# Eight diffusion steps on pairs of batches, with inputs and row norms moved

## The chip, the cores and the metric

The kernel runs on one core of one Trainium2 chip. The time is the device time of that core in microseconds (us), the median of three runs. The core has TensorE (PE: products, and transposes, called turns here), VectorE (DVE), ScalarE (ACT), GpSimd (POOL), and SyncE (SP), which issues transfers. TensorE's clock has two levels, 1.2 and 2.4 GHz; the profile gives the granted one as a share of full speed.

## The reference, cut to what matters

Eight residual layers on x of 16 batches x 512 nodes x 128 channels, all f32. The change touches one, the diffusion layer (L3_gnn), which runs before the last one:

```python
x = x + L3_gnn(layernorm(x), adj, ...)
# L3_gnn:
h = einsum('bnd,ed->bne', x, fc_in_w) + fc_in_b
w_eff = w * clip(d, 0, 1) @ w.T
for _ in range(8):                                  # dt = 1/8
    ax = einsum('nm,bmd->bnd', adj, h)
    h = h + dt * (sigmoid(alpha)[:, None] * 0.5 * (ax - h) + h @ w_eff - h + x0)
```

## The kernel before, in words

The stages run one after the other, each in a block of its own; between blocks all engines meet and SyncE clears the stage's semaphores. The block of the diffusion stage is the function `diffusion`. Its weights are loaded, and `M` (four blocks of 128 x 512, the adjacency with alpha, dt and the -h terms folded in) and `w2` (dt times the effective weight) are made once on VectorE.

Then a hardware loop over 16 batches, and in it one over 8 steps. State `hT` is 128 channels x 512 nodes. One step: TensorE turns `hT` in four pieces into bank 3 (line 3443), starts the weight product `w2` x `hT` in bank 4 (3445), waits for ScalarE's copy of bank 3 to `h` (3466), and adds the four operator products `h` x `M` to bank 4 (3448). In f32 each product of 512 columns shows as two records in the profile (two passes), so the four operator products are "x8". VectorE then writes bank 4 + `x0` to `hT` (3508) and signals `state_ready`, which the next turn waits for. After eight steps `hT` is turned once more (3452) and added to `X`, the resident activations (3476).

The input of a batch comes from the helper `Normalised`: VectorE works out mean, variance, and normalised rows of the next batch at the start of the current one (`ln.vector`), ScalarE takes the root (`ln.root`, line 2621, queued ahead of its first step's copy). After the add to `X`, TensorE turns the rows (2615), ScalarE copies them to `xt` (2626), TensorE multiplies by `fcT` (3438), VectorE adds the bias to make `hT` (3480) and scales `xt` to `x0` (3502).

A semaphore wait stands in its engine's own queue in program order; there is no planner. `RowNorms`, which the attention stage uses and the change brings here, does the norms of all 16 batches ahead: `means` on VectorE in two halves, `squares` (64 operations with a sum each, one root) on ScalarE, `norms` on VectorE; `rows` then normalises one batch in four ScalarE operations:

```python
    def rows(self, act, b, out):
        for q in range(TQ):
            t = b * TQ + q
            last = act.activation(out[:, q * 128:(q + 1) * 128], self.G.X[:, t, :], ACT.Identity,
                                  scale=self.rs[:, t:t + 1], bias=self.nmr[:, t:t + 1])
```

The last stage (`Mixture`, lines 1278 to 1592) starts with the same kind of norms and is written out flat, without hardware loops.

Of the kernel before, what the change touches and what calls it, by code (L numbers as in the profile page):

```python
# [13 lines left out]
B = 16  # L14
# [3382 lines left out]

def diffusion(nc, C, G, W):


    STEPS = 8
    DT = 1.0 / STEPS
    with ExitStack() as ctx:
        sb, sem = C.scope(ctx, "l3g")
        P8 = C.psum
        ln = Normalised(nc, C, G, sb, sem)
        M = sb("M", [128, 4, N])
        alpha, car = sb("alpha", [1, N]), sb("alpha_row", [128, N])
        eye = sb("eye", [128, 4, 128])
        wT, wd, w2 = sb("wT", [128, D]), sb("wd", [128, D]), sb("w2", [128, D])  # L3410
        dcl, fcT, fcb = sb("d", [128, 1]), sb("fcT", [128, D]), sb("fcb", [128, 1])
        x0 = sb("x0", [128, TOK])
        hT = sb("hT", [128, TOK])
        h = sb("h", [128, TQ, D])
        loaded, alpha_ready, alpha_active, wd_ready, w2_ready, ready = (
            sem(n) for n in ("loaded", "alpha_ready", "alpha_active", "wd_ready", "w2_ready", "ready"))
        h0_ready, state_ready, turned, h_copied, stepped = (
            sem(n) for n in ("h0_ready", "state_ready", "turned", "h_copied", "stepped"))
        block = C.block(ctx)
        SN = STEPS + 1  # L3420

        @block.sync
        def _(sp):
            for dst, src in ((M[:, :, :], W["adjT"].rearrange("(b p) n -> p b n", p=128)), (alpha[:, :], W["alpha"]),
                             (wT[:, :], W["wT"]), (dcl[:, :], W["d"]), (fcT[:, :], W["fcT"]), (fcb[:, :], W["fcb"])):
                sp.dma_start(dst, src).then_inc(loaded, 16)

        @block.tensor
        def _(pe):
            pe.wait_ge(loaded, 16 * 6)  # L3430
            pe.matmul(P8[:, 0, :], C.ones[0:1, :], alpha[:, :], start=True, stop=True).then_inc(alpha_ready, 1)
            pe.wait_ge(wd_ready, 1)
            pe.matmul(P8[:, 1, 0:D], wd[:, :], wT[:, :], start=True, stop=True).then_inc(w2_ready, 1)
            pe.wait_ge(ready, 1)
            with pe.Fori(0, B) as b:
                ln.tensor(pe, b)
                pe.wait_ge(ln.xt_ready, b + 1)
                pe.matmul(P8[:, 2, :], fcT[:, :], ln.xt[:, :], start=True, stop=True).then_inc(h0_ready, 1)
                with pe.Fori(0, STEPS) as s:

                    pe.wait_ge(state_ready, b * SN + s + 1)
                    for q in range(TQ):
                        last = pe.transpose(P8[:, 3, q * 128:(q + 1) * 128], hT[:, q * 128:(q + 1) * 128], C.ident[:, :])
                    last.then_inc(turned, 1)
                    pe.matmul(P8[:, 4, :], w2[:, :], hT[:, :], start=True, stop=False)
                    pe.wait_ge(h_copied, b * STEPS + s + 1)
                    for m in range(4):
                        last = pe.matmul(P8[:, 4, :], h[:, m, :], M[:, m, :], start=False, stop=(m == 3))  # L3448
                    last.then_inc(stepped, 1)
                pe.wait_ge(state_ready, b * SN + SN)  # L3450
                for q in range(TQ):
                    last = pe.transpose(P8[:, 3, q * 128:(q + 1) * 128], hT[:, q * 128:(q + 1) * 128], C.ident[:, :])
                last.then_inc(turned, 1)

        @block.scalar
        def _(act):
            act.wait_ge(alpha_ready, 1)
            act.activation(car[:, :], P8[:, 0, :], ACT.Sigmoid).then_inc(alpha_active, 1)

            def batch(b, ahead):  # L3460
                ln.turned(act, b)
                if ahead:
                    ln.root(act, b + 1)
                with act.Fori(0, STEPS) as s:
                    act.wait_ge(turned, b * SN + s + 1)
                    act.copy(flat(h[:, :, :]), P8[:, 3, :]).then_inc(h_copied, 1)  # L3466

            ln.root(act, 0)
            with act.Fori(0, B - 1) as b:
                batch(b, True)  # L3470
            batch(B - 1, False)

        @block.vector
        def _(v):
            def tt(*a):
                v.tensor_tensor(*a)
                v.drain()

            def ts(*a):
                v.tensor_scalar(*a)  # L3480
                v.drain()

            v.wait_ge(loaded, 16 * 6)
            ts(dcl[:, :], dcl[:, :], 0.0, 1.0, ALU.max, ALU.min)
            v.tensor_scalar(wd[:, :], wT[:, :], dcl[:, :], None, ALU.mult).then_inc(wd_ready, 1)
            v.wait_ge(w2_ready, 1)
            ts(w2[:, :], P8[:, 1, 0:D], DT, None, ALU.mult)
            v.wait_ge(alpha_active, 1)
            ts(car[:, :], car[:, :], 0.5 * DT, None, ALU.mult)
            tt(M[:, :, :], M[:, :, :], car[:, :].unsqueeze(1).broadcast_to([128, 4, N]), ALU.mult)  # L3490
            for m in range(4):
                blk = slice(m * 128, (m + 1) * 128)
                ts(eye[:, m, :], car[:, blk], -1.0, 1.0 - DT, ALU.mult, ALU.add)
                tt(eye[:, m, :], eye[:, m, :], C.ident[:, :], ALU.mult)
                tt(M[:, m, blk], M[:, m, blk], eye[:, m, :], ALU.add)
            v.drain().then_inc(ready, 1)

            def batch(b, ahead):
                v.wait_ge(h0_ready, b + 1)
                ts(hT[:, :], P8[:, 2, :], fcb[:, :], None, ALU.add)  # L3500
                v.wait_ge(ln.xt_ready, b + 1)
                v.tensor_scalar(x0[:, :], ln.xt[:, :], DT, None, ALU.mult)
                v.drain().then_inc(state_ready, 1)
                if ahead:
                    ln.vector(v, b + 1)
                with v.Fori(0, STEPS) as s:
                    v.wait_ge(stepped, b * STEPS + s + 1)
                    v.tensor_tensor(hT[:, :], P8[:, 4, :], x0[:, :], ALU.add)  # L3508
                    v.drain().then_inc(state_ready, 1)
                v.wait_ge(turned, b * SN + SN)  # L3510
                x = ln.rows(b)
                tt(x, x, P8[:, 3, :].rearrange("p (q d) -> p q d", q=TQ), ALU.add)
                v.drain().then_inc(ln.added, 1)


            ln.vector(v, 0)
            v.drain().then_inc(ln.added, 1)
            with v.Fori(0, B - 1) as b:
                batch(b, True)
            batch(B - 1, False)  # L3520


def store(nc, C, G, out):
# [111 lines left out]
```

## Time and profile before

| | |
|---|---|
| median of 3 runs | 13266.88 us (13254.98 to 13276.74) |
| the profiled execution | 13254.49 us, span 13252.5 us |
| TensorE busy (matmul) | 8012.7 us, 60% of the span |
| VectorE busy | 7844.9 us, 59% |
| ScalarE busy | 3368.0 us, 25% |
| mean granted clock | 0.628 |

Busy is the share of the span in which an engine works; on the whole kernel it averages over stages with different limits. The diffusion stage takes about 0.95 ms of it, from 11778 to 12723 us. "idle <-X" in a row is the idle time of that engine just before, and X what ended it; DVEq is VectorE's queue (a semaphore after a drain).

### The profile page before, as it was taken

To read this page: it belongs to the slowest core of one execution; us is meant where nothing else is said; L and a number is where in the kernel's file an instruction comes from. 1 tells how busy PE (TensorE), PEld (TensorE's weight loads), DVE (VectorE), ACT (ScalarE), POOL (GpSimd) and SP (SyncE) were. 2 spreads that over 40 slices of the span, in tenths; PEclk is the share of its full clock that TensorE was granted. 3 is DMA by queue.
4 is the path that set the end of the run, shared out by engine and by line. 5 is a ranking of instruction groups with operands and counts; after the bars stand their busy time and mean duration, and the time that the engine had idled before them with its cause. 6 is when DMAs were issued, how large, how long until landed. Compare 5 with 4: busy or idle time off the path is not lost. (4 is left out here: it accounts for less than half of the span.)

```text
span 13252.5 us, 140692 instructions
## 1 busy us (share of the span) xinstructions
PE 8012.7 (60%) x29090; PEld 5299.6 (40%) x29096; DVE 7844.9 (59%) x33763; ACT 3368.0 (25%) x11099; POOL 517.1 (4%) x757
## 2 busy tenths in 40 slices
PE   6677777666555977403444442013678459878779
PEld 5666666666554653102222221012444334433332
DVE  6666666665567888877888887786335442221211
ACT  2222222232223555203333331000023221110033
POOL 0000000000001432100000000000000000000000
PEclk5555555555556988755555555556778765579978
DMA  0000000000000000000000000000000000000000
GB/s 20 0 1 0 1 0 0 1 1 1 1 1 14 1 1 0 0 13 2 1 1 1 1 1 1 0 0 0 13 3 0 4 3 0 0 4 0 0 3 13
DMA packets 38116, 35.31 MB, mean 3 GB/s; under 512 B 9996, under 2 KB 29786, under 8 KB 37213
## 3 DMA queue, kind: packets, MB, share of 16 engines
q1 hardware_dynamic: 37474, 29.01, 0.8%
q14 instruction: 515, 4.22, 0.1%
q8 instruction: 127, 2.08, 0.1%
HBM read 20.51 MB, written 8.48 MB: 2 GB/s over the span
## 5 line engine op out<-in xcount | busy, mean ns | idle before, releaser
L754 PE MATMUL banks<-st_sgn,st_add 128*128 128x384 bf16 x768 | 367.1, 478 | 1088.3 <-ACT st_sgn L792 1088.3
L268 PE MATMUL banks<-tri_pair_p,ones 128*128 128x1 f32 x1022 | 299.6, 362 | 1191.9 <-DVEq L434 1139.5
L792 ACT ACTIVATE st_sgn<-st_ring 128x384 bf16<-128x384 f32 x768 | 401.3, 523 | 1467.5 <-DVEq L948 1467.5
L415 DVE CUSTOM_DVE_ANT_0 tri_work<-banks,tri_row 128x512 f32<-128x512 f32 (+3 forms) x1279 | 654.2, 553 | 200.2 <-PE banks L211 124.1
L268 PEld LDWEIGHTS banks<-tri_pair_p,ones 128*128 128x128 f32 x1022 | 256.0, 311 | 1271.4 <-DVEq L434 1191.5
L241 PE MATMUL banks<-ident,tri_cur_hot 128*128 128x128 f32 x2558 | 722.5, 448 | 0.0
L2168 PE MATMUL banks<-ident,ZR 128*128 128x128 f32 x96 | 21.6, 419 | 1149.8 <-PEq L1195 672.1
L910 DVE SCALAR_TENSOR_TENSOR st_w<-st_x,st_d,st_ring 128x192 f32<-128x192 f32 (+1 forms) x1278 | 534.6, 418 | 179.8 <-issue 121.0
L754 PEld LDWEIGHTS banks<-st_sgn,st_add 128*128 128x128 bf16 x768 | 80.4, 105 | 1367.5 <-issue 1367.5
L241 PEld LDWEIGHTS banks<-ident,tri_cur_hot 128*128 128x128 f32 x2558 | 606.1, 333 | 0.0
L262 PEld LDWEIGHTS banks<-tri_ZU,tri_cur_hot 128*128 128x128 f32 x2398 | 568.9, 333 | 0.0
L262 PE MATMUL banks<-tri_ZU,tri_cur_hot 128*128 128x12 f32 (+14 forms) x2398 | 523.5, 350 | 0.0
L3448 PE MATMUL banks<-l3g_M,l3g_h 128*128 128x512 f32 x1024 | 498.7, 632 | 34.9 <-ACT l3g_h L3466 34.9
L2168 PEld LDWEIGHTS banks<-ident,ZR 128*128 128x128 f32 x96 | 19.6, 226 | 1150.4 <-issue 1150.4
L931 DVE SCALAR_TENSOR_TENSOR st_ring<-st_ring,st_e,st_w 128x192 f32<-128x192 f32 x1026 | 429.0, 418 | 80.5 <-issue 4.7
L3508 DVE TENSOR_TENSOR l3g_hT<-banks,l3g_x 128x512 f32<-128x512 f32 x128 | 88.6, 692 | 647.9 <-PE banks L3448 647.9
L327 ACT COPY tri_ZU<-tri_Z 128x4 f32<-128x4 f32 (+3 forms) x511 | 99.8, 195 | 1323.8 <-DVEq L468 1323.8
L319 ACT ACTIVATE tri_sc<-tri_ZU,tri_f 128x4 f32<-128x4 f32 (+3 forms) x511 | 151.8, 297 | 1052.7 <-DVEq L425 923.9
L1704 PE MATMUL banks<-leaf_h,UT 128*128 128x128 f32 (+3 forms) x1280 | 389.5, 420 | 26.1 <-POOLq L1798 25.4
L731 PE MATMUL banks<-st_same,st_add 128*128 128x192 bf16 x1536 | 402.0, 364 | 1.2 <-ACT st_same L795 1.2
L312 ACT COPY tri_row<-banks 128x256 f32<-128x256 f32 (+1 forms) x895 | 278.9, 312 | 382.0 <-PE banks L241 375.0
L3381 DVE TENSOR_TENSOR l2f_hm<-l2f_hc,banks 128x512 f32<-128x512 f32 x128 | 88.1, 688 | 478.3 <-ACT l2f_hc L3357 478.3
(1012 smaller groups left out, 20726.5 us busy)
## 6 DMA issues: line engine op xcount, KB each, us to landing
x<-X SPq DMA_DIRECT2D x1, 4096.0 KB, 15.9
out<-X SPq DMA_DIRECT2D x1, 4096.0 KB, 15.9
tri_adj_rows<-in_adj SPq DMA_DIRECT2D x1, 1024.0 KB, 5.9
tri_adj_cols<-in_adjT SPq DMA_DIRECT2D x1, 1024.0 KB, 8.1
U<-in_adjT SPq DMA_DIRECT2D x1, 1024.0 KB
UT<-in_l0g_WihT SPq DMA_DIRECT2D x1, 1024.0 KB
ZTP<-in_l0g_WhhT SPq DMA_DIRECT2D x1, 1024.0 KB
l2g_mask<-in_adj SPq DMA_DIRECT2D x1, 1024.0 KB, 5.1
```

What stands on the lines that cost most here:

```text
L241: last = pe.matmul(P8[:, bank, b * 128:(b + 1) * 128], wide(b), C.ident[:, :], start=True, stop=True)
L262: pe.matmul(P8[:, 6, 0:2 + 2 * j], wide(b), ZU[:, b, 0:2 + 2 * j], start=(b == ph), stop=(b == 3))
L268: pe.matmul(P_sum, C.ones[:, :], pair_p[:, :], start=True, stop=True).then_inc(p_summed, 1)
L312: last = act.copy(row[:, b0 * 128:b1 * 128], P8[:, bank, b0 * 128:b1 * 128])
L415: v.tensor_tensor_reduce(work[:, b, c:N], PA[:, b, c:N], row[:, c:N], 1.0, 0.0, ALU.mult, ALU.add, q4[:, b:b + 1])
L731: pe.matmul(counts[:, s, 0:W], add[:, kind, :], same[:, (t - 1) // 2 % 4, (t - 1) % 2, :], start=False, stop=False, skip_group_check=True)
L754: pe.matmul(sums(c), add[:, EACH, :], flat(sgn[:, c % 8, :, :]), start=True, stop=False, skip_group_check=True)
L792: act.activation(sgn[:, c % 8, :, :], ring[:, r:r + 2, :], ACT.Sign).then_inc(signed, 1)
L910: stt(w[lanes, :], x[lanes, slot, :, :].rearrange("p c j -> p (c j)"), dm[lanes, t:t + 1], p1[lanes, :], ALU.subtract, ALU.mult)
L931: stt(row(t)[lanes, :], p2[lanes, :], em[lanes, t:t + 1], w[lanes, :], ALU.mult, ALU.add)
L1704: last = pe.matmul(o, self.wih[:, p - 1, g * D:(g + 1) * D], self.h[s][:, k:nw * p:p], start=True, stop=(k == 0))
L3448: last = pe.matmul(P8[:, 4, :], h[:, m, :], M[:, m, :], start=False, stop=(m == 3))
```

## The change

Batches are taken in 8 pairs; each of the two streams has its own buffers, semaphores and four PSUM banks (4s to 4s+3), and every engine's program takes the streams in turn within a step. The hardware loops are written out flat. The order of TensorE within a step of a stream is turn, weight product, (in the fifth step: the next pair's input turn and its product by `fcT`), wait for the copy, operator products. `RowNorms` replaces `Normalised`; ScalarE normalises the next pair's rows in the third step. M and w2 are made as before, `w2` through bank 4. VectorE's program in the stage starts with `ln.means` and has `ln.norms` behind the making of M; ScalarE has `ln.squares` behind the sigmoid of alpha.

```diff
-        ln = Normalised(nc, C, G, sb, sem)
+        ln = RowNorms(C, G, sb, sem)
         M = sb("M", [128, 4, N])
         alpha, car = sb("alpha", [1, N]), sb("alpha_row", [128, N])
         eye = sb("eye", [128, 4, 128])
         wT, wd, w2 = sb("wT", [128, D]), sb("wd", [128, D]), sb("w2", [128, D])
         dcl, fcT, fcb = sb("d", [128, 1]), sb("fcT", [128, D]), sb("fcb", [128, 1])
-        x0 = sb("x0", [128, TOK])
-        hT = sb("hT", [128, TOK])
-        h = sb("h", [128, TQ, D])
+        xn, xt, x0, hT, h = ([sb(f"{n}{i}", [128, TOK]) for i in range(2)] for n in ("xn", "xt", "x0", "hT", "h"))
         loaded, alpha_ready, alpha_active, wd_ready, w2_ready, ready = (
             sem(n) for n in ("loaded", "alpha_ready", "alpha_active", "wd_ready", "w2_ready", "ready"))
-        h0_ready, state_ready, turned, h_copied, stepped = (
-            sem(n) for n in ("h0_ready", "state_ready", "turned", "h_copied", "stepped"))
+        xn_ready, xt_turned, xt_ready, h0_ready, x0_ready, state_ready, turned, h_copied, stepped, added = (
+            [sem(f"{n}{i}") for i in range(2)] for n in
+            ("xn_ready", "xt_turned", "xt_ready", "h0_ready", "x0_ready", "state_ready", "turned", "h_copied", "stepped",
+             "added"))
+        SN = STEPS + 1
+        HALF = B // 2
...
-            pe.matmul(P8[:, 1, 0:D], wd[:, :], wT[:, :], start=True, stop=True).then_inc(w2_ready, 1)
+            pe.matmul(P8[:, 4, 0:D], wd[:, :], wT[:, :], start=True, stop=True).then_inc(w2_ready, 1)
             pe.wait_ge(ready, 1)
-            with pe.Fori(0, B) as b:
-                ln.tensor(pe, b)
-                pe.wait_ge(ln.xt_ready, b + 1)
-                pe.matmul(P8[:, 2, :], fcT[:, :], ln.xt[:, :], start=True, stop=True).then_inc(h0_ready, 1)
-                with pe.Fori(0, STEPS) as s:
-                    pe.wait_ge(state_ready, b * SN + s + 1)
-                    for q in range(TQ):
-                        last = pe.transpose(P8[:, 3, q * 128:(q + 1) * 128], hT[:, q * 128:(q + 1) * 128], C.ident[:, :])
-                    last.then_inc(turned, 1)
-                    pe.matmul(P8[:, 4, :], w2[:, :], hT[:, :], start=True, stop=False)
-                    pe.wait_ge(h_copied, b * STEPS + s + 1)
-                    for m in range(4):
-                        last = pe.matmul(P8[:, 4, :], h[:, m, :], M[:, m, :], start=False, stop=(m == 3))
-                    last.then_inc(stepped, 1)
-                pe.wait_ge(state_ready, b * SN + SN)
+            def inputs(i, s):
+                pe.wait_ge(xn_ready[s], i + 1)
                 for q in range(TQ):
-                    last = pe.transpose(P8[:, 3, q * 128:(q + 1) * 128], hT[:, q * 128:(q + 1) * 128], C.ident[:, :])
-                last.then_inc(turned, 1)
+                    last = pe.transpose(P8[:, 4 * s, cols(q)], xn[s][:, cols(q)], C.ident[:, :])
+                last.then_inc(xt_turned[s], 1)
+                pe.wait_ge(xt_ready[s], i + 1)
+                pe.matmul(P8[:, 4 * s + 1, :], fcT[:, :], xt[s][:, :], start=True, stop=True).then_inc(h0_ready[s], 1)
+            def turn(s):
+                for q in range(TQ):
+                    last = pe.transpose(P8[:, 4 * s + 2, cols(q)], hT[s][:, cols(q)], C.ident[:, :])
+                last.then_inc(turned[s], 1)
+            for s in range(2):
+                inputs(0, s)
+            for i in range(HALF):
+                for n in range(STEPS):
+                    for s in range(2):
+                        pe.wait_ge(state_ready[s], i * SN + n + 1)
+                        if n == 0 and i:
+                            pe.wait_ge(added[s], i)
+                        turn(s)
+                        pe.matmul(P8[:, 4 * s + 3, :], w2[:, :], hT[s][:, :], start=True, stop=False)
+                        if n == 4 and i + 1 < HALF:
+                            inputs(i + 1, s)
+                        pe.wait_ge(h_copied[s], i * STEPS + n + 1)
+                        for k in range(4):
+                            last = pe.matmul(P8[:, 4 * s + 3, :], h[s][:, cols(k)], M[:, k, :], start=False, stop=(k == 3))
+                        last.then_inc(stepped[s], 1)
+                for s in range(2):
+                    pe.wait_ge(state_ready[s], i * SN + SN)
+                    turn(s)

         @block.scalar
         def _(act):
             act.wait_ge(alpha_ready, 1)
             act.activation(car[:, :], P8[:, 0, :], ACT.Sigmoid).then_inc(alpha_active, 1)
-            def batch(b, ahead):
-                ln.turned(act, b)
-                if ahead:
-                    ln.root(act, b + 1)
-                with act.Fori(0, STEPS) as s:
-                    act.wait_ge(turned, b * SN + s + 1)
-                    act.copy(flat(h[:, :, :]), P8[:, 3, :]).then_inc(h_copied, 1)
-            ln.root(act, 0)
-            with act.Fori(0, B - 1) as b:
-                batch(b, True)
-            batch(B - 1, False)
+            ln.squares(act, [xn[0], xn[1]])
+            act.wait_ge(ln.norms_ready, 1)
+            def normalised(i, s):
+                ln.rows(act, 2 * i + s, xn[s]).then_inc(xn_ready[s], 1)
+            def inputs(i, s):
+                act.wait_ge(xt_turned[s], i + 1)
+                if i:
+                    act.wait_ge(x0_ready[s], i)
+                act.copy(xt[s][:, :], P8[:, 4 * s, :]).then_inc(xt_ready[s], 1)
+            for s in range(2):
+                normalised(0, s)
+            for s in range(2):
+                inputs(0, s)
+            for i in range(HALF):
+                for n in range(STEPS):
+                    for s in range(2):
+                        act.wait_ge(turned[s], i * SN + n + 1)
+                        act.copy(h[s][:, :], P8[:, 4 * s + 2, :]).then_inc(h_copied[s], 1)
+                        if n == 2 and i + 1 < HALF:
+                            normalised(i + 1, s)
+                        if n == 4 and i + 1 < HALF:
+                            inputs(i + 1, s)

         @block.vector
         def _(v):
...
+            ln.means(v)
...
             v.drain().then_inc(ready, 1)
-            def batch(b, ahead):
-                v.wait_ge(h0_ready, b + 1)
-                ts(hT[:, :], P8[:, 2, :], fcb[:, :], None, ALU.add)
-                v.wait_ge(ln.xt_ready, b + 1)
-                v.tensor_scalar(x0[:, :], ln.xt[:, :], DT, None, ALU.mult)
-                v.drain().then_inc(state_ready, 1)
-                if ahead:
-                    ln.vector(v, b + 1)
-                with v.Fori(0, STEPS) as s:
-                    v.wait_ge(stepped, b * STEPS + s + 1)
-                    v.tensor_tensor(hT[:, :], P8[:, 4, :], x0[:, :], ALU.add)
-                    v.drain().then_inc(state_ready, 1)
-                v.wait_ge(turned, b * SN + SN)
-                x = ln.rows(b)
-                tt(x, x, P8[:, 3, :].rearrange("p (q d) -> p q d", q=TQ), ALU.add)
-                v.drain().then_inc(ln.added, 1)
-            ln.vector(v, 0)
-            v.drain().then_inc(ln.added, 1)
-            with v.Fori(0, B - 1) as b:
-                batch(b, True)
-            batch(B - 1, False)
+            ln.norms(v)
+            for i in range(HALF):
+                for s in range(2):
+                    v.wait_ge(h0_ready[s], i + 1)
+                    v.tensor_scalar(hT[s][:, :], P8[:, 4 * s + 1, :], fcb[:, :], None, ALU.add)
+                    v.tensor_scalar(x0[s][:, :], xt[s][:, :], DT, None, ALU.mult)
+                    v.drain().then_inc(state_ready[s], 1)
+                    v.drain().then_inc(x0_ready[s], 1)
+                for n in range(STEPS):
+                    for s in range(2):
+                        v.wait_ge(stepped[s], i * STEPS + n + 1)
+                        v.tensor_tensor(hT[s][:, :], P8[:, 4 * s + 3, :], x0[s][:, :], ALU.add)
+                        v.drain().then_inc(state_ready[s], 1)
+                for s in range(2):
+                    v.wait_ge(turned[s], i * SN + SN)
+                    t = (2 * i + s) * TQ
+                    x = flat(G.X[:, t:t + TQ, :])
+                    tt(x, x, P8[:, 4 * s + 2, :], ALU.add)
+                    v.drain().then_inc(added[s], 1)
```

## Rows read from the trace of the kernel before

**Rows 1.** Windows of three stages: busy us (count) by engine, TensorE's granted clock, DMA:
```profile
10930.00:11790.00 860.00, 762.66 (x1924) 359.02 (x1924) 182.22 (x384) 105.90 (x167) 0.00 (x0) 0.58 0.00 1
...
11797.00:12722.00 925.00, 733.78 (x1952) 308.07 (x1952) 190.25 (x365) 87.67 (x160) 0.00 (x0) 0.93 0.00 0
...
12818.00:13232.00 414.00, 412.41 (x862) 117.83 (x863) 64.96 (x96) 155.90 (x264) 0.00 (x0) 0.87 0.00 0
```
**Rows 2.** Groups by line of the diffusion stage: busy, mean ns, idle before:
```profile
L3508 DVE TENSOR_TENSOR l3g_hT<-banks,l3g_x 128x512 f32<-128x512 f32 x128 | 88.6, 692 | 647.9 <-PE banks L3448 647.9
```
**Rows 3.** Timeline: start, us, engine, line, operation; one steady step:
```profile
12047.88 0.66 PE L3443 MATMUL banks<-ident,l3g_hT 128*128 128x128 f32 x4 [0.81 <-DVEq L3509]
...
12048.38 1.02 PE L3445 MATMUL banks<-l3g_hT,l3g_w 128*128 128x512 f32 x2
...
12048.58 0.59 ACT L3466 COPY l3g_h<-banks 128x512 f32<-128x512 f32 x1 [5.26 <-PE banks L3443]
...
12049.21 0.30 PEld L3448 LDWEIGHTS banks<-l3g_M,l3g_h 128*128 128x128 f32 x2 [0.64 <-ACT l3g_h L3466]
...
12049.24 3.68 PE L3448 MATMUL banks<-l3g_M,l3g_h 128*128 128x512 f32 x8
...
12052.95 0.69 DVE L3508 TENSOR_TENSOR l3g_hT<-banks,l3g_x 128x512 f32<-128x512 f32 x1 [5.15 <-PE banks L3448]
```
**Rows 4.** Timeline, the boundary of two batches:
```profile
12088.02 0.69 DVE L3508 TENSOR_TENSOR l3g_hT<-banks,l3g_x 128x512 f32<-128x512 f32 x1 [5.16 <-PE banks L3448]
...
12088.80 0.66 PE L3452 MATMUL banks<-ident,l3g_hT 128*128 128x128 f32 x4 [0.81 <-DVEq L3509]
...
12089.62 0.69 DVE L3476 TENSOR_TENSOR X<-X,banks 128x512 f32 x1 [0.90 <-PE banks L3452]
...
12093.05 0.75 DVE L3480 TENSOR_SCALAR l3g_hT<-banks,l3g_fcb 128x512 f32<-128x512 f32 x1 [2.74 <-PE banks L3438]
...
12094.39 1.12 PE L3443 MATMUL banks<-ident,l3g_hT 128*128 128x128 f32 x4 [1.38 <-DVEq L3503]
```
**Rows 5.** Timeline of ScalarE, input copy of the first and the last batch:
```profile
11801.56 0.59 ACT L2626 COPY l3g_xt<-banks 128x512 f32<-128x512 f32 x1 [3.27 <-PE banks L2615]
...
12667.01 0.59 ACT L2626 COPY l3g_xt<-banks 128x512 f32<-128x512 f32 x1 [7.27 <-PE banks L2615]
```
**Rows 6.** Timeline, start of the diffusion stage:
```profile
11786.96 1.28 ACT L2621 ACT_TABLE_LOAD   x1
...
11805.65 1.11 PE L3443 MATMUL banks<-ident,l3g_hT 128*128 128x128 f32 x4 [1.38 <-DVEq L3503]
...
11810.21 6.66 PE L3448 MATMUL banks<-l3g_M,l3g_h 128*128 128x512 f32 x8 [1.74 <-ACT l3g_h L3466]
```
**Rows 7.** Timeline, start of the last stage:
```profile
12723.37 8.69 DVE L1278 TENSOR_REDUCE l3f_nmean<-X 128x64 f32<-128x8192 f32 x1 [1.62 <-PEq L57]
...
12732.40 0.40 ACT L1465 ACTIVATE l3f_xn<-X,l3f_nmean 128x128 f32<-128x128 f32 x1 [16.60 <-DVEq L1282]
...
12758.45 0.35 ACT L1468 ACTIVATE l3f_sd<-l3f_ssq,l3f_eps 128x64 f32<-128x64 f32 x1
...
12761.10 3.19 ACT L1474 ACTIVATE l3f_xn<-X,l3f_nmr,l3f_rs 128x128 f32<-128x128 f32 x8 [2.30 <-DVEq L1291]
```
**Rows 8.** Timeline, a dense stretch of the last stage:
```profile
13101.31 1.12 PE L1423 MATMUL banks<-l3f_work,l3f_w 128*128 128x512 f32 x2
...
13102.27 0.60 PE L1393 MATMUL banks<-ident,l3f_xn 128*128 128x128 f32 x4
...
13102.47 0.69 ACT L1541 ACTIVATE l3f_work<-banks,l3f_b 128x512 f32<-128x512 f32 x1 [1.19 <-PE banks L1423]
...
13102.71 1.02 PE L1438 MATMUL banks<-l3f_work,l3f_w 128*128 128x512 f32 x2
...
13103.66 1.12 PE L1444 MATMUL banks<-l3f_work,ident 5*128 5x512 f32 x2
...
13104.71 1.12 PE L1455 MATMUL banks<-l3f_work,l3f_w 64*128 64x512 f32 x2
```

More of the change, by code:

```diff
@@ L3411, in diffusion, with cols @@
         dcl, fcT, fcb = sb("d", [128, 1]), sb("fcT", [128, D]), sb("fcb", [128, 1])
-        x0 = sb("x0", [128, TOK])
-        hT = sb("hT", [128, TOK])
-        h = sb("h", [128, TQ, D])
+        xn, xt, x0, hT, h = ([sb(f"{n}{i}", [128, TOK]) for i in range(2)] for n in ("xn", "xt", "x0", "hT", "h"))
         loaded, alpha_ready, alpha_active, wd_ready, w2_ready, ready = (
             sem(n) for n in ("loaded", "alpha_ready", "alpha_active", "wd_ready", "w2_ready", "ready"))
-        h0_ready, state_ready, turned, h_copied, stepped = (
-            sem(n) for n in ("h0_ready", "state_ready", "turned", "h_copied", "stepped"))
+        xn_ready, xt_turned, xt_ready, h0_ready, x0_ready, state_ready, turned, h_copied, stepped, added = (
[4 more added lines that the diff above has]
+        HALF = B // 2
         block = C.block(ctx)
-        SN = STEPS + 1
+        def cols(i, w=128):
+            return slice(i * w, (i + 1) * w)
         @block.sync
@@ L3486, in _ @@
             v.wait_ge(w2_ready, 1)
-            ts(w2[:, :], P8[:, 1, 0:D], DT, None, ALU.mult)
+            ts(w2[:, :], P8[:, 4, 0:D], DT, None, ALU.mult)
             v.wait_ge(alpha_active, 1)
```

## The prediction

> **What bounds the kernel now.** I read four views, in this order. The windows by stage first: in the diffusion stage TensorE is busy 733.8 of 925.0 us at a mean granted clock of 0.93, while VectorE and ScalarE are busy 190 and 88 us [rows 1]. No engine is full, so the stage is bound by a chain. The groups by line then name it: VectorE's state addition idles 647.9 us before its 128 runs and every microsecond of that waits for the four operator products [rows 2]. The timeline of one steady step shows the loop closed: TensorE turns the state (12047.88), starts the weight product (12048.38), ScalarE copies the turned state (12048.58, 0.59 us), TensorE starts the operator products (12049.21), VectorE adds (12052.95) [rows 3], and 0.78 us after an addition starts the next turn follows (12088.02 to 12088.80 [rows 4]). Seven steps lie between the turns at 12047.88 and 12088.80 [rows 3, 4]: one step is 5.85 us. Only its last part leaves TensorE without work; the rest is TensorE's own pace. Last the boundary of two batches [rows 4] and the starts of the first and last batch: from 11801.56 to 12667.01 for 15 batches is 57.70 us a batch [rows 5]. Eight steps are 46.8 of that, so 10.9 us go at each boundary: add to X, turn the next input, its product, the hidden state, all in series, and a first step that is slowed by ScalarE's root (queued ahead of its copy) and by the clock. The four turns at 12094.39 take 1.12 us where those at 12088.80 take 0.66: the clock has dropped to its lower level, 1.2 GHz, during the thin stretch before [rows 4].
>
> **Two batches side by side: the step.** The sum is made for TensorE as a full engine: while VectorE adds for one stream, TensorE turns, multiplies and accumulates for the other. The instructions per batch and step do not change. Their pace without the stall is read in two pieces.
> (a) Turn to operator products. In the steady step it is 12049.21 - 12047.88 = 1.33 us, set by turn (0.70 to the copy's start), copy (0.59) and a semaphore [rows 3]. TensorE's own path is as long: 0.50 to the weight product and two passes of it, 0.86 which ends with the operator's first pass at 12049.24 [rows 3]. In a dense stretch of the last stage four turns take 0.44 to the next product rather than 0.50 [rows 8], so I take 1.31.
> (b) Operator products to the other stream's turn. The adder that waits for them starts 12052.95 - 12049.21 = 3.74 us after them. In the dense stretch the reader of a product starts 13102.47 - 13102.27 = 0.20 us after the turns queued behind that product [rows 8]. So the next turn starts 3.54 us after the products.
> A batch-step is 4.85 us instead of 5.85. Bounds: every pass at the bare 0.43 us pitch inside the eight ((3.68 - 0.69) / 7 [rows 3]), 3.43 + 0.86 + 0.44 for the turns, gives 4.73; the turns at 0.50 and 0.19 for a weight load ahead of the eight (a product behind a product comes after 1.05, 13103.66 to 13104.71, not 0.86 [rows 8]) gives 0.50 + 0.86 + 3.62 = 4.98. A pair of batches is 16 x 4.85 = 77.6 us. VectorE needs 0.69 and ScalarE 0.59 of each 4.85, so neither becomes late.
>
> **Weight product ahead of the operator.** It already stands ahead of the wait for the copy in the loop of before (12048.38 against 12049.21); per stream nothing moves, cost nothing. It goes on hiding the copy; without it the copy would cost about 0.9 us a batch-step.
>
> **Next inputs in the fifth step.** Per stream TensorE issues four turns and one 512-column product behind the weight product, and waits for ScalarE in between. From the turn of the step: turns of the input at 1.31, done 0.66 later and copied (0.59 + 0.06) by 2.65, product 0.86, operator products at 3.5 instead of 1.31: 2.2 us a stream, 4.4 a pair. Behind that wait stand this stream's operator products and the whole step of the other stream; VectorE and ScalarE then wait with them. Bounds: 1.3 (work alone, no wait) and 2.6 (all starts 0.2 later). ScalarE's normalising in the third step is four operations of 0.39 to 0.40 (8 take 3.19 [rows 7]), 1.6 us, issued behind a copy and 4.85 - 0.59 ahead of the next: hidden. If ScalarE were full it would cost 1.6 a batch. The added waits for `x0_ready` and `added` are for events 4 steps, and one instruction, old: nothing.
>
> **Boundary of a pair.** Time 0 is the end of TensorE's issue of stream 1's last products. Stream 0 is turned at 0. VectorE adds stream 1's state 0.20 to 0.89, turn at 0.97 (0.78 from add to turn, 12088.02 to 12088.80 [rows 4]). X of stream 0 is added at about 0.95 to 1.64; X of stream 1 starts 0.82 after its turn (12089.62 - 12088.80 [rows 4]), 1.80 to 2.49. From the hidden state's start to the turn it is 12094.39 - 12093.05 = 1.34, x0 included [rows 4]: first turn of the next pair at 3.85. Only the first stream's is exposed. A full pair with its inputs and boundary is 77.6 + 4.4 + 3.85 = 85.85 us, against 115.4 for two batches. Seven are 601.0; the last is 77.6 + 2.5 (to the last X) = 80.1. Clock at the boundary: a thin stretch from 12088.02 to 12094.39 dropped it before [rows 4]; this one is 3.85 with two turns in it. Bounds 0 and 3 us each (all eight passes low, 6.66 against 3.68 [rows 3, 6]); I take 0.7, 5 us for seven.
>
> **Row norms first.** Removed: 16 times the per-batch norm on VectorE, which lay beside TensorE except where ScalarE's root held the first copy. Added at the start, in series: ScalarE's table load ends at 11788.24 [rows 6]; 64 squares last as in the next stage, 12758.45 - 12732.40 = 26.05; root to first normalised rows 2.65; so rows start at 11816.9 [rows 7]. The 8.7 us of means on VectorE lie ahead of the squares, and push the preparing of M by about 10 us, to before 11816: hidden under the squares. Two streams' rows take 1.6 and 3.2 us, then TensorE does turns, waits for the copy, product, twice in its order, at the lower clock (turns 1.1, product 1.7): 11818.6, 11819.7, copy to 11820.75, 11822.5, and the second 11823.5, 11824.2, 11826. First turn at 11826.3 against 11805.65 [rows 6], so +20.7 us; bounds +16 and +25. Then the clock is low as it was in the first step of before, whose eight passes took 6.66 us instead of 3.68 [rows 3, 6]: +3.3 with the turns ahead of them.
>
> **Flat code instead of loops.** In the last stage, whose code is flat, TensorE is busy 412.4 of 414.0 us [rows 1], so at most 1.6 us of 414 can be code coming late, 2.6 for this stage; I take 0. The Trainium skill, Runtime: NRT & Kernel Launch, section Instruction fetch mechanics, says a taken branch can force a fetch of its target and that flat code is preferred; this trace shows steps of one 5.85 length to 0.01 around the branch, so it gives no gain here. By that rule a stall per turn of the loop would be saved; nothing in the sum rests on it. Twelve more semaphores are cleared at the end: 0.5 us, between 0 and the whole 1.62 us gap [rows 7].
>
> **The sum.** 11826.3 + 3.3 + 601.0 + 80.1 + 5 = 12515.7 for the last X, + 1.62 + 0.5 = 12517.8 for the start of the next stage, which was 12723.37 [rows 7]: 205.6 us less. The profiled execution took 13254.49 us with a span of 13252.5; it lies 12.4 us under the median of the runs shown, 13266.88, and at the low end of their spread. Against the median: 13266.88 - 205.6 = 13061 us. Its own range: pitch -17 to +17, clock -5 to +16, start -5 to +4, inputs -12 to +6, code +3, the clock's phase in the last stage and the runs' spread about +/-12; not all at once: 13035 to 13090.
>
> **Rivals.**
> A. Exposed weight loads. TensorE has real semaphore waits at each handover, and in the last stage a product behind a satisfied wait comes 1.05 us after the other, not 0.86 (13103.66 to 13104.71 [rows 8]). If weight product and operator each pay it, a batch-step is 0.50 + 1.05 + 3.62 = 5.17, +41 us: 13102. For it: the same engine and widths. Against it: within a group without a wait none is seen, and weight product follows turns without one.
> B. The clock swings. In the last stage TensorE is busy all the time and has 0.87 [rows 1]. At that level 128 x 4.85 becomes 128 x 5.57: +93, 13154. Against it: the low stretches there hold products of 5 and 64 rows; here all have 128, and steady steps run at 1.00. The Trainium skill, TensorE: Matmul & The Clock Gate, section A second HAM failure mode: psum-queue depth-cycling, warns that moving through banks with micro-idles makes the clock swing; two streams go through twice the banks. The trace so far does not bear that out: the idle of 0.8 us in every step of before left it high.
> C. Slower. The lower clock holds for the stage, as in the stage before it: busy 762.7 of 860.0 us and still 0.58 [rows 1]. Then 128 x 4.85 / 0.58 is 449 us more: 449 - 206 = +243, 13510. It decides from a mean clock of 1 / (1 + 206 / 621) = 0.75 down. Against it: the same instructions had 0.93.
> D. The streams do not overlap, because TensorE works in order and each wait holds both. Then the step stays 5.85 and only boundaries gain: +128 us, 13189. Against it: each stream's event is 4 us old when TensorE asks for it.
>
> **How the numbers follow.** Forecast 0.84, A 0.07, B 0.04, C 0.03, D 0.02. The likeliest gives 13061. Its own range holds it 9 times in 10, 0.76; reaching up to A adds what is needed: 13035 to 13120. A measurement can tell 0.2%, 27 us, from no change. Every case but C is faster by more; 0.96 faster, 0.01 within, 0.03 slower.
>
> **What would show it.** Copies of h alternate between streams every 4.8 to 4.9 us; VectorE's state addition comes 3.7 us after its products start; the fifth step is 2.2 us longer; 85 to 87 us a pair; TensorE idle under 4 us at a boundary and clock over 0.97 from the second step on; first turn near 11826; next stage near 12518. Pitches near 5.2 speak for A, a clock under 0.9 for B or C, 5.85 for D. A start later than 11835, or idle of TensorE inside steps, would make the sum wrong.

## The result, and the profile after

| | before | after |
|---|---|---|
| median | 13270.61 us (4 runs, 13254.98 to 13276.74) | 13059.4 us (4 runs, 13051.05 to 13060.89) |
| the profiled execution | 13254.49 us | 13060.56 us |
| diffusion stage, first table load to the next stage's reduction | 945.25 us | 731.26 us |
| ahead of it | 11778.12 us | 11792.82 us |
| last stage, from its reduction to the end of the span | 529.13 us | 534.52 us |

The ratio is 0.9841, with a 95% interval of 0.9824 to 0.9858: faster, by 1.6% or 211 us in the medians. The forecast was 13061 us. In the profiled executions the stage lost 214.0 us; the code around it, which is the same, took 14.7 and 5.4 us more in this execution.

Windows of the changed kernel, as in [rows 1] (stretch, length, busy time and count of TensorE, weight loads, VectorE, ScalarE, GpSimd, then the granted clock; the second line is the whole last stage):

```profile
11833.00:12522.00 689.00, 657.76 (x1952) 306.84 (x1952) 116.92 (x176) 107.39 (x205) 0.00 (x0) 0.99 0.00 0
12524.00:13058.00 534.00, 457.65 (x1056) 159.05 (x1056) 85.92 (x131) 221.84 (x500) 0.14 (x1) 0.79 0.03 10
```

TensorE is now busy 95% of the first stretch, from its first input turn to the end of the stage's work, and its clock is at the upper level for nearly all of it (0.99). Groups by line, where [rows 2] stood; the first line is the operator products of the kernel before:

```profile
L3448 PE MATMUL banks<-l3g_M,l3g_h 128*128 128x512 f32 x1024 | 498.7, 632 | 34.9 <-ACT l3g_h L3466 34.9
...
L3466 PE MATMUL banks<-l3g_M,l3g_h 128*128 128x512 f32 x1024 | 471.8, 603 | 0.0
L3538 DVE TENSOR_TENSOR l3g_hT<-banks,l3g_x 128x512 f32<-128x512 f32 x128 | 88.5, 692 | 560.0 <-PE banks L3466 560.0
```

TensorE never idles ahead of the operator products now; before it did for 34.9 us in all. VectorE still idles, but now behind a full engine. The timeline of one steady step of a stream, against [rows 3]:

```profile
12032.29 0.60 PE L3449 MATMUL banks<-ident,l3g_hT 128*128 128x128 f32 x4
12032.50 0.69 DVE L3538 TENSOR_TENSOR l3g_hT<-banks,l3g_x 128x512 f32<-128x512 f32 x1 [4.12 <-PE banks L3466]
12032.73 1.02 PE L3461 MATMUL banks<-l3g_hT,l3g_w 128*128 128x512 f32 x2
12032.93 0.58 ACT L3496 COPY l3g_h<-banks 128x512 f32<-128x512 f32 x1 [4.23 <-PE banks L3449]
12033.41 1.65 ACT L2799 ACTIVATE l3g_xn<-X,l3g_nmr,l3g_rs 128x128 f32<-128x128 f32 x4
12033.59 3.68 PE L3466 MATMUL banks<-l3g_M,l3g_h 128*128 128x512 f32 x8
12037.11 0.60 PE L3449 MATMUL banks<-ident,l3g_hT 128*128 128x128 f32 x4
```

VectorE's addition at 12032.50 is the other stream's. Turn, weight product, operator products and the next turn follow each other with no idle in brackets: 4.81 us. It is TensorE's pace: 0.44 + 0.86 + 3.52. ScalarE's four normalisings (third step) end long before its next copy.

The boundary of a pair, against [rows 4]:

```profile
11924.00 0.69 DVE L3538 TENSOR_TENSOR l3g_hT<-banks,l3g_x 128x512 f32<-128x512 f32 x1 [4.12 <-PE banks L3466]
11924.77 0.66 PE L3449 MATMUL banks<-ident,l3g_hT 128*128 128x128 f32 x4 [0.38 <-DVEq L3539]
11924.81 0.69 DVE L3505 TENSOR_TENSOR X<-X,banks 128x512 f32<-128x512 f32 x1
11925.67 0.69 DVE L3505 TENSOR_TENSOR X<-X,banks 128x512 f32<-128x512 f32 x1 [0.17 <-PE banks L3449]
11926.55 0.75 DVE L3531 TENSOR_SCALAR l3g_hT<-banks,l3g_fcb 128x512 f32<-128x512 f32 x1 [0.19 <-issue]
11927.22 0.42 DVE L3532 TENSOR_SCALAR l3g_x<-l3g_xt 128x512 f32<-128x512 f32 x1
11927.72 0.66 PE L3449 MATMUL banks<-ident,l3g_hT 128*128 128x128 f32 x4 [2.29 <-DVEq L3533]
```

The first stream's last turn starts at 11923.80. From 11924.00 to the next pair's first turn at 11927.72 VectorE has five pieces of work with gaps of at most 0.19 us between them (state, X, X, hidden state, x0), and TensorE idles 0.38 and then 2.29 us for it. The start, against [rows 6]:

```profile
11827.57 1.28 ACT L2784 ACT_TABLE_LOAD   x1
11828.86 0.35 ACT L2784 ACTIVATE l3g_sd<-l3g_ssq,l3g_eps 128x64 f32<-128x64 f32 x1
11831.43 3.19 ACT L2799 ACTIVATE l3g_xn<-X,l3g_nmr,l3g_rs 128x128 f32<-128x128 f32 x8 [2.22 <-DVEq L2794]
11840.61 1.06 PE L3449 MATMUL banks<-ident,l3g_hT 128*128 128x128 f32 x4
```

The stage begins at 11792.82, so the first turn comes after 47.8 us; it was 27.5 before.

### The profile page after: what moved, and what is told of

It reads as the page before. It is cut to its first block and busy times, and to the rows that moved or that the text cites. A ratio compares the mean times of both kernels' runs of the same rounds, so it can differ in the third digit from the quotient of the medians.

```text
span 13058.6 us, 138979 instructions
## 1 busy us (share of the span) xinstructions
PE 7951.3 (61%) x29090; PEld 5302.8 (41%) x29096; DVE 7778.7 (60%) x33583; ACT 3412.5 (26%) x11276; POOL 516.0 (4%) x757
## 5 line engine op out<-in xcount | busy, mean ns | idle before, releaser
L2168 PEld LDWEIGHTS banks<-ident,ZR 128*128 128x128 f32 x96 | 19.4, 223 | 1149.3 <-issue 1149.3
L3466 PE MATMUL banks<-l3g_M,l3g_h 128*128 128x512 f32 x1024 | 471.8, 603 | 0.0
```

Source lines behind the costliest of these rows:

```text
L3466: last = pe.matmul(P8[:, 4 * s + 3, :], h[s][:, cols(k)], M[:, k, :], start=False, stop=(k == 3))
```

## The experiments

"Stage" is the length as in the table. "Step" and "boundary" are distances between two of ScalarE's 128 copies of h. The stage differed by 2.7 us between two profiles of the changed kernel (last section of this part), while the rest of the same code varies: in the thirteen profiles the part ahead took 11777.6 to 11806.0 us, the last stage 516.9 to 542.4.

### Streams one after the other

```diff
-                for n in range(STEPS):
-                    for s in range(2):
+                for s in range(2):
+                    for n in range(STEPS):
```

> The changed kernel with its two loops over steps and streams exchanged: stream 0 runs its eight steps, then stream 1; buffers, flat code, row norms first, inputs in the fifth step stay. 'Stage' is the time from the diffusion block's first table load to the next stage's reduction: 945.3 us before, 731.3 after. My theory (the gain of the pairs is the handover of a step, 5.85 less 4.81): each of 128 steps goes back to 5.85, stage about 731 + 133 = 864. Rival (the gain comes from flat code, more buffers or the norms, not from the alternation): steps stay near 4.8, stage 731 to 750.

Stage 848.9 us. The steps are 5.84 to 5.85 again, but for the one that changes streams (4.81), the fifth ones with the inputs in them (8.00, again 1.03 more than the 6.97 of the changed kernel) and four first steps after a drop of the clock or the start (7.3 to 7.5). With flat code, double buffers and the norms first in place, the alternation is worth 848.9 - 731.3 = 117.7 us, 55% of the gain. It is less than the 133 expected, since only 14 of a pair's 16 distances go back: the change of streams and the boundary stay as they were; 8 x 14 x 1.04 is 116. The rival falls.

```profile
11879.43 0.69 DVE L3538 TENSOR_TENSOR l3g_hT<-banks,l3g_x 128x512 f32<-128x512 f32 x1 [5.16 <-PE banks L3466]
11880.21 0.66 PE L3449 MATMUL banks<-ident,l3g_hT 128*128 128x128 f32 x4 [0.81 <-DVEq L3539]
```

The 0.81 us in brackets, VectorE's addition seen from TensorE, is what the changed kernel's steps do not have.

### Weight product behind the wait

```diff
                         turn(s)
-                        pe.matmul(P8[:, 4 * s + 3, :], w2[:, :], hT[s][:, :], start=True, stop=False)
                         pe.wait_ge(h_copied[s], i * STEPS + n + 1)
+                        pe.matmul(P8[:, 4 * s + 3, :], w2[:, :], hT[s][:, :], start=True, stop=False)
```

> The changed kernel with the weight product behind the wait for ScalarE's copy, still ahead of the four operator products. Theory: it covers the copy also with two streams, since TensorE works in order; a step then lasts 1.27 to the copy's end, 0.86 and 3.54 = 5.67 us, stage 731 + 110 = 841. Rival: with two streams the copy is covered anyway, steps stay 4.81, stage 731 to 735.

Stage 840.3 us, steps 5.67, both as the theory has them; the fifth steps are 7.02, hardly longer than before the edit (6.97), since the inputs stand between turn and copy's use there.

```profile
12009.12 0.59 ACT L3496 COPY l3g_h<-banks 128x512 f32<-128x512 f32 x1 [5.08 <-PE banks L3449]
12009.76 1.12 PE L3464 MATMUL banks<-l3g_hT,l3g_w 128*128 128x512 f32 x2 [0.67 <-ACT l3g_h L3496]
```

TensorE idles 0.67 us for the copy in every step but the fifth. Here the second stream does not cover a wait that stands inside the first one's program; what stands between request and use does. So the place of the weight product is worth nearly as much as the alternation (109.0 us against 117.7); the loop of before had it already.

### Inputs behind the last turns

```diff
-                        if n == 4 and i + 1 < HALF:
-                            inputs(i + 1, s)
...
                     turn(s)
+                if i + 1 < HALF:
+                    for s in range(2):
+                        inputs(i + 1, s)
```

> The changed kernel with the next pair's inputs behind the last turns of a pair instead of in the fifth step. Theory 1: the two fifth steps lose their surplus of 2.16 us each, and at the boundary TensorE's 3.96 us hole takes most of the input work up; by the program order the next turn comes 6 us after the last products, so a pair gets 8.3 - 6.0 = 2.3 us shorter, stage about 715. Rival: the inputs are a chain (turn, copy, product, hidden state) that only the steps hide, the boundary grows by the whole of it twice, 8 us or more and the clock drops, stage 745 to 765.

Stage 711.8 us, 19.4 less than the changed kernel: theory 1, and a little more. The fifth steps are 4.81 instead of 6.97, the boundary's copies 10.76 us apart instead of 8.78; a pair gains 2 x 2.16 - 1.98 = 2.34, seven 16.4. The other 3 us are the clock, which does not drop at any boundary (1.00 from the second step on); the changed kernel's drop at the last one cost 2.9:

```profile
11836.00:12491.00 655.00, 641.71 (x1925) 297.85 (x1923) 114.44 (x172) 104.28 (x197) 0.00 (x0) 1.00 0.00 0
11991.78 0.66 PE L3449 MATMUL banks<-ident,l3g_hT 128*128 128x128 f32 x4 [0.38 <-DVEq L3541]
...
11992.27 0.60 PE L3442 MATMUL banks<-ident,l3g_xn 128*128 128x128 f32 x4
...
11993.54 1.12 PE L3445 MATMUL banks<-l3g_xt,l3g_fcT 128*128 128x512 f32 x2 [0.67 <-ACT l3g_xt L3487]
...
11996.74 0.60 PE L3449 MATMUL banks<-ident,l3g_hT 128*128 128x128 f32 x4
```

The first line is a window, the rest the timeline. Where the change put the inputs, each product and each wait for a copy was added to a full TensorE. Here the same instructions run while VectorE adds to X and TensorE had nothing to do.

### The loops written out flat, nothing else

```diff
-            with pe.Fori(0, B) as b:
+            for b in range(B):
...
-                with pe.Fori(0, STEPS) as s:
+                for s in range(STEPS):
```

The same on ScalarE and VectorE.

> The kernel before, with the hardware loops of the diffusion stage written out flat and nothing else. Theory: the loops' branches cost nothing on the chain, steps stay 5.85 and the stage 943 to 948. Rival (the rule on fetches after taken branches): each turn of a loop hides a stall, steps 5.7 or less, stage 925 or less.

Stage 928.3 us, 17 less than before, though steps are 5.84 to 5.85 in both. Neither expectation holds as it stood: the steps gain nothing, as the theory has it, but boundaries do. The shortest distance over a boundary was 14.54 us (7 of 15) and is 14.20 to 14.22 (8 of 15); and the first step of a batch, 5.8 where the clock is high and 7.5 to 8.9 where it is not, is short in 7 of 16 batches against 2 of 16 before. The boundaries add up to 7.4 us less, the first steps to 9.4.

```profile
11971.68 0.66 PE L3452 MATMUL banks<-ident,l3g_hT 128*128 128x128 f32 x4 [0.81 <-DVEq L3509]
11972.37 0.69 DVE L3476 TENSOR_TENSOR X<-X,banks 128x512 f32<-128x512 f32 x1 [0.78 <-PE banks L3452]
...
12202.94 0.66 PE L3443 MATMUL banks<-ident,l3g_hT 128*128 128x128 f32 x4 [1.38 <-DVEq L3503]
...
12206.52 0.21 ACT L2621 ACTIVATE l3g_ln_sd<-l3g_ln_var 128x4 f32<-128x4 f32 x1 [6.14 <-DVEq L2601]
12206.63 0.57 ACT L3466 COPY l3g_h<-banks 128x512 f32<-128x512 f32 x1
```

From the turn to the addition to X it is 0.69 us here and 0.82 in [rows 4]. That is 0.13 of the 0.33; the rest lies between the next batch's first turn, ScalarE's root and the copy behind it. The addition's place in X and its wait depend on the loop's counter, which may be why it starts later; no run separates it. So at most 5 us of the 17 (15 x 0.33) come from the boundary itself, and the rest goes with the clock. One profile of each kernel stands behind that part, and it may be partly chance. The Trainium skill (Runtime: NRT & Kernel Launch, Instruction fetch mechanics) says that a taken branch can stall on a fetch of its target, and that flat code is preferred. The outcome agrees, 17 us less; whether any of it is a fetch no run here shows, and the branch of a step costs nothing that can be seen.

The last three lines show what a boundary still holds: the first turn of a batch at 12202.94, and its copy only at 12206.63, behind the root at 12206.52.

### Row norms first, one stream

The kernel with one stream and flat loops, `RowNorms` instead of `Normalised`:

```diff
-                ln.turned(act, b)
-                if ahead:
-                    ln.root(act, b + 1)
+                act.wait_ge(ln.xt_turned, b + 1)
+                act.copy(ln.xt[:, :], P8[:, 7, :]).then_inc(ln.xt_ready, 1)
...
+                    if s == 2 and ahead:
+                        ln.rows(act, b + 1, ln.xn).then_inc(ln.xn_ready, 1)
```

> One stream as before, flat code, but with the row norms of all batches first and a batch's rows normalised on ScalarE in the third step of the one before. Stage 945.3 us before. Theory: the squares in series cost 20 us at the start, and each of 15 batches gains the stall of its first step (operator products 4.5 us after the turn instead of 1.3 in the trace of before) and some of the low clock, 2 to 3.2 us each: stage 917 to 935. Rival: the norms on VectorE were hidden anyway, so the stage only gets longer, 960 to 966.

Stage 914.9 us: 30.4 less than before, 13.4 less than with flat loops alone, 2 below the range of the theory. The first copy comes 46.8 us after the stage's start instead of 31.3: 15.5 lost. The first step's copy no longer stands behind the root and starts 0.69 us after its turn instead of 3.69 (lines above and below). A boundary at the high clock is so 11.27 instead of 14.20, but only one of the 15 stays high; in the other 14 the clock drops, with 12.68 and a first step of 6.87. All boundaries and first steps together give 29.0 back. The norms first pay, but only a little.

```profile
11896.86 0.66 PE L3453 MATMUL banks<-ident,l3g_hT 128*128 128x128 f32 x4 [1.39 <-DVEq L3517]
...
11897.55 0.59 ACT L3475 COPY l3g_h<-banks 128x512 f32<-128x512 f32 x1 [3.26 <-PE banks L3453]
```

With this run and the first one the gain can be laid out in one order: flat loops 17.0 us, norms first 13.4, second set of buffers with the inputs in the fifth step 914.9 - 848.9 = 66.0, alternation 117.7. The third part was given no run of its own; it is what lies between these two. In another order the parts could differ.

### Input turn and product in two steps

```diff
-                        if n == 4 and i + 1 < HALF:
+                        if n == 3 and i + 1 < HALF:
                             inputs(i + 1, s)
+                        if n == 4 and i + 1 < HALF:
+                            product(i + 1, s)
```

> The changed kernel with the input's turn in the fourth step and its product in the fifth, so that TensorE never waits for the copy of the input. Theory: of the 2.16 us surplus of a fifth step 1.3 is work and 0.87 the wait; 14 waits go, stage 731.3 - 12 = 719. Rival: the surplus is weight loads and starts, not the wait, stage 729 to 732.

Stage 718.5 us. The steps concerned are 5.17 and 5.59 instead of 4.81 and 6.97: a surplus of 1.14 us a stream instead of 2.16, 14 x 1.02 = 14.3. The first copy comes 2.4 us earlier too, and the first step, 6.23 in the changed kernel, is 4.82. Some 8 us of this are given back by the clock: in 5 of 7 pairs the step after the boundary is 6.2 to 6.5 us, though the hole in TensorE is the same as in the changed kernel (8.78 from copy to copy), where one drop cost 2.9. The theory had 719, from 12 us of waits alone. That the stage comes within 1 us of it is chance: 14.3 of waits and 3.8 at the start were gained, and 5.3 net lost by the clock.

### Hidden states ahead of the additions to X

```diff
                 last.then_inc(turned[s], 1)
...
-                    turn(s)
+                    turn(s, 0)
...
+                if i + 1 < HALF:
+                    for s in range(2):
+                        hidden(i + 1, s)
                 for s in range(2):
                     v.wait_ge(turned[s], i * SN + SN)
```

> The changed kernel with the hidden states of the next pair made ahead of the additions to X on VectorE; for this the last turn of a batch goes to the bank of the input's turn, which is free by then. Theory: the boundary of 3.96 us is VectorE's queue (state, X, X, hidden state, x0); without the two X in it 1.6 us less, seven times: stage about 720. Rival: the boundary is TensorE's, or the clock's: stage 729 to 733.

Stage 716.9 us, 3 below the theory. The boundary is 7.12 instead of 8.78 each time, 1.66 less, and the clock never drops.

```profile
12011.75 0.69 DVE L3543 TENSOR_TENSOR l3g_hT<-banks,l3g_x 128x512 f32<-128x512 f32 x1 [4.12 <-PE banks L3466]
12012.63 0.75 DVE L3532 TENSOR_SCALAR l3g_hT<-banks,l3g_fcb 128x512 f32<-128x512 f32 x1 [0.19 <-issue]
12013.30 0.42 DVE L3533 TENSOR_SCALAR l3g_x<-l3g_xt 128x512 f32<-128x512 f32 x1
12013.80 0.66 PE L3451 MATMUL banks<-ident,l3g_hT 128*128 128x128 f32 x4 [0.62 <-DVEq L3534]
```

TensorE idles 0.62 us ahead of the next pair instead of 2.29. Of the 14.3 us, 11.6 are this and 2.8 the one drop of the clock that the changed kernel's profile had; the theory had only the first.

### Norms of the first pair first

```diff
-            ln.squares(act, [xn[0], xn[1]])
+            ln.squares2(act, junk, 0, 8)
+            ln.root2(act, 0)
...
+                        if i == 0 and 1 <= u <= 8:
+                            ln.squares2(act, junk, 8 + (u - 1) * 7, 8 + u * 7)
```

> The changed kernel with the norms of the first pair alone ahead of the steps; the squares of the other 56 tiles go between ScalarE's copies of the first pair's steps, and the second pair's inputs into the seventh step. Theory: the first turn comes about 28 to 30 us after the stage's start instead of 47.8, and 7 squares (2.9 us) fit into the 4.2 us that ScalarE has free per step: stage 711 to 714. Rival: the squares push the copies back, or M is late, and the gain at the start is given back in the first pair: stage 722 or more.

Stage 707.8 us, 23.4 less and 3 below the range of the theory. Of the gain, 20.5 are at the start and the rest again the one drop of the clock. The first copy comes 28.4 us after the stage's start instead of 48.9, and the steps with seven squares between their copies are 4.81 like the others.

### The three together, and the changed kernel again

> The changed kernel once more, timed beside the next two. Theory: its stage is bound by TensorE's program and lasts 730 to 734 us again (731.3 in its first profile), while the rest of the kernel may differ by 10 us or more, since the last stage's length was 517 to 535 us in ten kernels that share its code. Rival: the stage itself varies as much.

> Three edits together on the changed kernel: input turn and product in two steps, hidden states ahead of the additions to X, norms of the first pair first (718.5, 716.9 and 707.8 us alone, from 731.3). Theory: they are separate places and add up: 731.3 - 12.8 - 14.4 - 23.5 = 681 us, 691 if the clock drops after the boundaries as it did in five of seven with the split inputs. Rival: the edits share a place (ScalarE's or VectorE's free time), so that one takes another's gain back: 700 or more.

The kernel with three edits has the diffs of the three sections above; the second pair's input turn stands in the seventh step of the first and its product in the eighth. The last one adds:

```diff
-                            product(i + 1, s)
+                            if s == 0:
+                                product(i + 1, s)
...
                     turn(s, 0)
+                if i + 1 < HALF:
+                    product(i + 1, 1)
```

> As the kernel with the three edits, but the second stream's input product stands behind the last turns of the pair, in TensorE's hole. Theory: 0.78 us less for each of seven pairs, 5.5 us, stage 676 to 686. Rival: the product delays the next pair's first turn by as much as it saves, stage as before this edit.

| | stage | median | ratio to before |
|---|---|---|---|
| changed kernel again | 728.5 us | 13066.64 us | 0.9845 (0.9828 to 0.9861) |
| three edits | 681.7 us | 13010.76 us | 0.9803 (0.9787 to 0.9819) |
| three edits, one product late | 676.5 us | 13018.16 us | 0.9804 (0.9788 to 0.9820) |

The changed kernel's stage is 728.5 us now, 1.5 below the range I gave; the 2.7 us between its two profiles are the last boundary of the first, where the clock dropped (below). The part ahead differed by 6.2 us and the last stage by 7.9. The edits add up as the theory has it, 49.6 us together against the changed kernel's first profile, 46.8 against its second. The late product is worth 5.2 us of stage (5.5 expected) but nothing in the median, which cannot show so little. The version with three edits beats both kernels, by 2.0% and 0.4%.

```profile
11818.00:12473.00 655.00, 643.97 (x1940) 303.22 (x1940) 119.60 (x185) 127.53 (x311) 0.00 (x0) 1.00 0.00 0
```

Its window: busy 98% at the full clock. What is left in the stage is TensorE's own work and some 28 us of start.

## Why the prediction was right, point by point

**The bound.** Right: a chain before, TensorE after. Alternating the streams took the handover out of the steps (first experiment), 117.7 of the 214.0 us.

**The step.** 4.85 predicted, 4.81 measured, 5 us over 128. The reader's lead of 0.20 us in [rows 8] was the right figure to carry over (12032.50 - 12032.29 = 0.21). I set the turn to operator products at 1.31; it is 12033.59 - 12032.29 = 1.30. The rest of the difference is in the operator products, 3.52: I had started them from the weight load's row, 0.03 earlier than the product's. Rival A's 5.17 is out.

**Weight product.** Costed at nothing in the change, with about 0.9 us a step if its cover were gone: 0.86 when it was (5.67 against 4.81).

**Inputs.** 2.2 predicted, 2.16 measured. Its split into 1.3 of work and 0.9 of wait holds roughly: 1.14 are left when the wait is gone, so the wait was 1.02. What I did not ask is whether the place was a good one: I took the fifth step as cover, and the sum itself said that TensorE had no room there and 2.3 us at the boundary.

**Boundary.** 3.85 predicted, 3.97 measured (8.78 - 4.81), of which 1.66 are the two additions to X.

**Start.** +20.7 predicted, +20.3 measured (47.8 - 27.5), through a slightly different order: the table for the root is loaded behind the squares, not ahead of them. The low clock there cost 1.9 us (the second turn 6.69 after the first) where I had 3.3: TensorE had been at work on the inputs for 7.4 us when the steps began, with two gaps of 0.83 and 0.68 us, and I counted none of that. That this work is the reason is not shown, but with the two turns and the two products close together (the split inputs) the first step was 4.82, at the upper level from the start.

**The clock at boundaries.** 5 us predicted; 2.9 in the first profile, 0 in the second. The one case (turns of 1.12 us as in [rows 4]):

```profile
12439.34 1.12 PE L3449 MATMUL banks<-ident,l3g_hT 128*128 128x128 f32 x4 [2.27 <-DVEq L3533]
12441.96 5.27 PE L3466 MATMUL banks<-l3g_M,l3g_h 128*128 128x512 f32 x8
```

**Semaphores.** 0.5 predicted; VectorE's idle between the stages is 2.27 against 1.62 in [rows 7], 0.65.

**Flat code.** The step that failed, with no effect on the total. I took 0 as the gain because steps of one length stood on both sides of the branch. In that experiment the flat loops took 17 us less, none of it in the steps: up to 5 at the batch boundaries, the rest with a clock that dropped less often, in one profile of each. The sum for the changed kernel was built up from its own instructions and not from the boundary of before, so it did not need the term.

**The total.** -205.6 predicted for the stage's part, -214.0 measured. Of the 8.4 between, about 5 are the step, 2 the boundaries' clock, 1.4 the start's clock, 0.6 the inputs and 0.4 the first turn, less 0.8 for the boundary. That the median is within 2 us of the forecast is luck. In the profiles the rest of the same code took 20.1 us more after the change, which the stage's 8.4 do not make up; in the medians the kernel gained 211.2 us where 205.6 were forecast, and the median of before had moved up by 3.7 us between the two sets of runs.

**Rivals.** B, C and D are out: clock 0.99, steps 4.81. Against B the prediction set the products of 5 and 64 rows in the last stage; that these lower the clock no run shows, and in the trace of before they also ran at the upper level there (1.00 from 12900 to 12910). The Trainium skill (TensorE: Matmul & The Clock Gate, A second HAM failure mode: psum-queue depth-cycling) describes a kernel whose clock swings as it cycles through banks with TensorE briefly idle between groups. That was not seen here: with twice as many banks in turn the mean clock of the stage was higher, 0.99 against 0.93. The steady steps ran at the upper level in both kernels, so the lower mean before lies at the start and the boundaries. No run changed the banks alone.

## What to carry to other kernels

When one engine waits for another once per step of a chain, put a second independent chain beside it, and count the engine that then becomes full: its own instructions from dense rows of the same trace gave the new step within 1%. Once it is full, work that was "hidden" in it is exposed (2.16 us for each input here); move such work to the holes that remain, at the ends of the chains. Prepare ahead of the first step only what the first pair needs: the preparations for all the other batches, which fitted between the copies, cost 20.5 us when they stood in front.

## What the runs showed of the hardware

The clock's drop in a hole of TensorE is not a matter of the hole's length alone. With the same 8.78 us from copy to copy and the same two turns in it, it dropped in 1 of 7 boundaries of the changed kernel, 0 of 7 in its second profile, 0 of 7 with the shorter start, and 5 of 7 with the split inputs; with 0.81 us of idle time in each step ahead of it (streams one after the other) in 3 of 7. With 0.67 us in each step (weight product behind the wait), where the boundary is 9.63, it dropped in 7 of 7; with the hole filled or shortened (10.76 with inputs in it, 7.12) in none. What decides in between stays open. A drop costs 1.4 to 2.9 us.

The same code in front took between 11777.6 and 11806.0 us from one execution to the next, and the last stage, TensorE full with products of 5 and 64 rows in it, 516.9 to 542.4. A change of ten microseconds in one stage cannot be read from the total of a few runs; the stage's own length in the trace shows it.
